# Nine groups of dummy transposes in TensorE's program, and the first weight transfers issued by ScalarE

**Profiler page.** The page is one execution under the profiler, slowest core; times in us unless marked ns, Lnnn a source line. Parts: engine busy times, 40 slices in busy tenths (PEclk is TensorE's granted clock), DMA queues, the critical chain, the costliest instruction groups (busy, mean ns, idle before and its releaser), DMA issues.

```text
span 782.9 us, 16007 instructions
## 1 busy us (share of the span) xinstructions
PE 730.5 (93%) x5616; PEld 530.7 (68%) x5616; DVE 506.9 (65%) x1620; ACT 456.6 (58%) x1250; POOL 147.5 (19%) x284
## 2 busy tenths in 40 slices
...
## 3 DMA queue, kind: packets, MB, share of 16 engines
...
## 4 chain that ended last, share of the span: by engine, by line
PE 81%; DVE 12%; ACT 3%; issue 2%; SPq 1%; POOL 1%; DMA 0%; POOLq 0%; DVEq 0%; ACTq 0%
PE ring L1034 18%; PE ring L1042 8%; PE ring L1106 8%; PE scores L1060 8%; PE ring L1222 8%; PE ring L1132 8%; DVE maxima L799 6%; PE scores L1083 5%; PE ring L1021 4%; PE scores L1098 4%; PE ring L1202 3%; PE ring L1151 2%; PE ring L1126 2%; DVE acc L972 1%; ACT probsT L621 1%
## 5 line engine op out<-in xcount | busy, mean ns | idle before, releaser
L606 ACT ACTIVATE probs<-scores,neg_max 128x256 f32<-128x256 f32 x272 | 126.4, 480 | 35.8 <-DVE neg_max L789 26.9
L799 DVE TENSOR_REDUCE maxima<-scores 128x2 f32<-128x512 f32 x128 | 79.6, 684 | 52.3 <-PE scores L1083 52.2
L789 DVE TENSOR_REDUCE neg_max<-scores 128x2 f32<-128x512 f32 x136 | 90.9, 678 | 14.2 <-PE scores L1060 11.4
L621 ACT ACTIVATE probsT<-scores 128x512 f32<-128x512 f32 x128 | 67.1, 603 | 40.9 <-PE scores L1098 40.8
L1106 PE MATMUL ring<-ident,probs 128*128 128x128 f32 x544 | 80.0, 279 | 1.4 <-DVE probs L833 0.8
L1106 PEld LDWEIGHTS ring<-ident,probs 128*128 128x128 f32 x544 | 60.9, 141 | 23.1 <-issue 15.3
L1060 PE MATMUL scores<-k1T,q 64*128 64x256 f32 x512 | 69.8, 399 | 3.2 <-ACT probsT L621 2.4
L570 POOL COPY inv_wide<-inv 128x256 f32<-128x256 f32 x64 | 25.7, 402 | 238.6 <-DVE inv L824 207.0
L1132 PE MATMUL ring<-probsT,v 128*64 128x256 f32 x512 | 69.4, 392 | 0.0
L673 ACT ACTIVATE hT<-ring,b 128x256 f32<-128x256 f32 x128 | 54.2, 483 | 25.4 <-PE ring L1034 25.3
L1222 PE MATMUL ring<-w,hT 128*128 128x128 f32 x512 | 68.0, 280 | 0.0
...
## 6 DMA issues: line engine op xcount, KB each, us to landing
...
```

Source lines behind the costliest of these rows:

```text
L606: ins = nc.scalar.activation(probs[:, g, a, t, :], score_bank[plan.banks[exp]][:, t, :], ACT.Exp, bias=neg_max[:, g, a, t:t + 1], scale=1. ...
L621: nc.scalar.activation(turned_tile(("e0", h, n)), score_bank[h % PER][:], ACT.Exp, scale=1.0).then_inc(probs_ready, 1)
L789: nc.vector.tensor_reduce(neg_max[:, g, a, :], score_bank[plan.banks[exp]][:], axis=AXIS_X, op=ALU.max, negate=True).then_inc(max_ready, 1)
L799: nc.vector.tensor_reduce(maxima[:, r, :, at], score_bank[j][:], axis=AXIS_X, op=ALU.max, negate=True).then_inc(max_ready, 1)
```

**Starting point.**

| what | before |
|---|---|
| median of the runs | 780.87 us |
| profiled execution, time | 784.61 us |
| profiled execution, span | 782.9 us |
| TensorE matmul busy (PE) | 730.5 us, 93% of the span |
| VectorE, ScalarE busy | 506.9 us, 456.6 us |
| mean granted TensorE clock | 0.971 of full speed |
| chain that ended last | PE 81%, VectorE 12%, ScalarE 3% of the span |
| transposes of 128 x 128 at L1106 | 544, busy 80.0 us in all |

**Computes.**

```python
x = x + L0_xattn(layernorm(x), ctx)     # one head; both sides normalised; softmax(q k / sqrt(128)) v Wo
x = x + L0_ffn(layernorm(x))            # encoder layer: 16 heads of 8, then a mixture of 8 experts, top 2, relu, 256 hidden
x = x + L1_xattn(layernorm(x), ctx)     # 16 heads of 64
x = x + L1_ffn(layernorm(x))            # 8 experts of 64 hidden, top 2, gelu, and one shared expert
```

**Change tried.** A new job `warm:COUNT:k` issues COUNT transposes of the identity by itself into the ring bank that the next job will overwrite, after the wait that this next job would make for the bank. No engine reads their result. Six groups stand in `START` (30, 26, 24, 28, 6 and 8 transposes) and three in `END` (24, 20 and 6), 172 in all. TensorE's wait for the constants moves from its first job to its start. The 13 transfers of `early` are issued by ScalarE before its first job, no longer by SyncE behind the loads of the two sequences. A number of jobs also change places with a neighbour in all four lists, in `TURN` too.

```diff
 START["pe"]
-        ctxT:0:0 ctxnT:0:0 xT:0:0 v0x:0:0 k0x:0:0 q0x:0:0 sx:0:0 ctxT:0:1 ctxnT:0:1 tx:0:0 xT:0:1 vx:0:0 q0x:0:1 k0x:0:1 o0x:0:0 srcT:0:0 q0:0:0
+        ctxT:0:0 warm:30:0 ctxnT:0:0 xT:0:0 v0x:0:0 k0x:0:0 q0x:0:0 sx:0:0 ctxT:0:1 ctxnT:0:1 warm:26:1 tx:0:0 xT:0:1 vx:0:0 q0x:0:1 k0x:0:1 o0x:0:0
+        warm:24:2 srcT:0:0 q0:0:0 k0:0:0 v0:0:0 k1:0:0 q_scores:0:0 k1:1:0 v0x:0:1 mt:0:0 k_scores:0:0 k1:2:0 q_scores:1:0 v0o:0:0 k1:3:0 mt:1:0
...
+        sx:0:1 v0o:3:0 ot:3:0 o0nT:0:0 tx:0:1 o0:0:0 vx:0:1 v1:1:0 o0x:0:1 warm:28:3 srcT:0:1 x1T:0:0 q0:0:1 k0:0:1 gate0:0:0 h:2:0 v0:0:1
...
+        q_scores:2:1 y:1:0 h:7:0 h:6:0 h:5:0 ot:0:1 mt:2:1 y:4:0 v0o:1:1 k_scores:2:1 y:6:0 y:5:0 y:7:0 q_scores:3:1 ot:1:1 v0o:2:1 ctxnT:0:2
+        warm:6:4 mt:3:1 warm:8:5 k_scores:3:1 ot:2:1 ctxT:0:2 xaT:0:0 q1:0:0 q1:1:0 s1:0:0 v0o:3:1 q1:2:0 ot:3:1 q1:3:0 o0nT:0:1 s1:1:0 o0:0:1 ta:0:0
...
 END["pe"]
+        vo:3:-1 s1:7:-1 tb:5:-1 ta:6:-1 vo:4:-1 tb:6:-1 vo:5:-1 ta:7:-1 tb:7:-1 vo:6:-1 vo:7:-1 o1:0:-1 warm:24:0 xfT:0:-1 gate1:0:-1 f:2:-1 f:1:-1
+        f:0:-1 warm:20:1 w1T:0:-1 g:0:-1 g:1:-1 g:2:-1 g:3:-1 warm:6:2 shared:0:-1 wb1:0:-1""",
...
         def load_weights(sp):
-            for weights, loaded in ((early, w_l0x), (layer0, w_l0), (layer1, w_l1), (moe, w_moe), (ffn, w_ffn)):
+            for weights, loaded in ((layer0, w_l0), (layer1, w_l1), (moe, w_moe), (ffn, w_ffn)):
...
+                for to, of in early:
+                    act.dma_start(to, of).then_inc(w_l0x, 16)
                 run(SOFT, {"e1": e1_part, "ex": ex_part, "e0": e0_part, "ta": lambda p, n: turned_out(("ta", p, n), ("e1", 2 * p, n)),
...
             def _(pe):
                 opened = []
+                pe.wait_ge(made, MADE)
...
+                def warm_part(count, _):
+
+                    if len(opened) >= RING:
+                        pe.wait_ge(*was_read(*opened[-RING]))
+                    for _ in range(count):
+                        nc.tensor.transpose(ring[len(opened) % RING][:, 0:P], ident[:], ident[:])
...
                 def ctxT_part(_, n):
-                    if n == 0:
-                        pe.wait_ge(made, MADE)
                     pe.wait_ge(ctx_loaded[n % 2], 16 * (n // 2 + 1))
```

More of the change, by code:

```diff
@@ new lines @@
+        k_scores:1:0 q_scores:2:0 v0o:1:0 v1:0:0 mt:2:0 ot:1:0 k_scores:2:0 v1:3:0 ot:0:0 q_scores:3:0 v0o:2:0 v1:2:0 mt:3:0 k_scores:3:0 ot:2:0
+        sx:0:1 v0o:3:0 ot:3:0 o0nT:0:0 tx:0:1 o0:0:0 vx:0:1 v1:1:0 o0x:0:1 warm:28:3 srcT:0:1 x1T:0:0 q0:0:1 k0:0:1 gate0:0:0 h:2:0 v0:0:1
+        q_scores:0:1 h:1:0 h:0:0 h:3:0 mt:0:1 k_scores:0:1 q_scores:1:1 v0o:0:1 w0T:0:0 y:0:0 mt:1:1 h:4:0 k_scores:1:1 wb0:0:0 y:2:0 y:3:0
+        q_scores:2:1 y:1:0 h:7:0 h:6:0 h:5:0 ot:0:1 mt:2:1 y:4:0 v0o:1:1 k_scores:2:1 y:6:0 y:5:0 y:7:0 q_scores:3:1 ot:1:1 v0o:2:1 ctxnT:0:2
@@ new lines @@
+        warm:6:4 mt:3:1 warm:8:5 k_scores:3:1 ot:2:1 ctxT:0:2 xaT:0:0 q1:0:0 q1:1:0 s1:0:0 v0o:3:1 q1:2:0 ot:3:1 q1:3:0 o0nT:0:1 s1:1:0 o0:0:1 ta:0:0
+        v0x:0:2 k0x:0:2 xT:0:2 s1:2:0 tb:0:0 q0x:0:2 ta:1:0 x1T:0:1 s1:3:0 vo:0:0 tb:1:0 gate0:0:1 ta:2:0 h:0:1 sx:0:2 tb:2:0 vo:1:0 h:1:1 ta:3:0
+        h:2:1 tb:3:0 s1:4:0 vo:2:0 w0T:0:1 s1:5:0 vo:3:0 tx:0:2 y:0:1 h:4:1 ta:4:0 y:1:1 h:5:1 tb:4:0 ta:5:0 y:4:1 wb0:0:1 s1:6:0 s1:7:0 y:2:1 vx:0:2
+        ta:6:0 vo:4:0 o0x:0:2 tb:5:0 h:6:1 h:3:1 vo:5:0 tb:6:0 y:3:1 y:6:1 h:7:1 srcT:0:2 vo:6:0 k0:0:2 tb:7:0 q0:0:2 y:5:1 y:7:1 v0:0:2 ta:7:0""",
@@ L82 @@
     SOFT: """
-        ctxT:0:0 v0x:0:0 k0x:0:0 ctxT:0:1 ex:0:0 tx:0:0 srcT:0:0 k0x:0:1 k0:0:0 k1:1:0 k1:0:0 v0x:0:1 v0:0:0 e0:0:0 e0:1:0 e0:2:0 e0:3:0 v0o:0:0
+        ctxT:0:0 v0x:0:0 k0x:0:0 ctxT:0:1 ex:0:0 tx:0:0 srcT:0:0 k0x:0:1 k0:0:0 v0:0:0 k1:1:0 k1:0:0 v0x:0:1 e0:0:0 e0:1:0 e0:2:0 e0:3:0 v0o:0:0
         k1:3:0 k1:2:0 e0:4:0 e0:5:0 e0:6:0 e0:7:0 v1:0:0 v0o:1:0 e0:8:0 e0:9:0 e0:10:0 e0:11:0 v1:3:0 v1:2:0 v0o:2:0 e0:12:0 e0:13:0 e0:14:0 e0:15:0
@@ L86 @@
         h:4:0 e0:4:1 e0:5:1 e0:6:1 e0:7:1 h:7:0 h:6:0 h:5:0 e0:8:1 e0:9:1 v0o:1:1 e0:10:1 e0:11:1 v0o:2:1 e0:12:1 e0:13:1 e0:14:1 ctxT:0:2 xaT:0:0
[L87 to L89 removed]
+        q1:0:0 e0:15:1 v0o:3:1 q1:1:0 e1:0:0 q1:2:0 q1:3:0 o0nT:0:1 e1:1:0 ta:0:0 k0x:0:2 v0x:0:2 e1:2:0 e1:3:0 x1T:0:1 ta:1:0 e1:4:0 i1:0:0 e1:5:0
@@ L90 @@
+        ta:2:0 h:0:1 e1:6:0 i1:1:0 e1:7:0 h:1:1 ta:3:0 pick0:0:1 h:2:1 ex:0:2 i1:2:0 e1:8:0 e1:9:0 i1:3:0 tx:0:2 h:4:1 ta:4:0 e1:10:0 h:5:1 ta:5:0
+        e1:11:0 e1:12:0 e1:13:0 ta:6:0 i1:4:0 h:6:1 h:3:1 i1:5:0 e1:14:0 e1:15:0 h:7:1 srcT:0:2 i1:6:0 k0:0:2 v0:0:2 ta:7:0""",
     ELEM: """
-        moments_ctx:0:0 moments_x:0:0 normal_x:0:0 moments_m1:0:0 normal_ctx:0:0 ctxnT:0:0 normal_m1:0:0 moments_x:0:1 xT:0:0 q0x:0:0 moments_ctx:0:1
-        normal_x:0:1 mx:0:0 normal_ctx:0:1 moments_m1:0:1 dx:0:0 normal_m1:0:1 ctxnT:0:1 xT:0:1 vx:0:0 q0x:0:1 o0x:0:0 moments_src:0:0 normal_src:0:0
+        moments_ctx:0:0 moments_x:0:0 normal_x:0:0 moments_m1:0:0 normal_ctx:0:0 ctxnT:0:0 normal_m1:0:0 moments_x:0:1 xT:0:0 moments_ctx:0:1 q0x:0:0
@@ L93 @@
+        normal_x:0:1 normal_ctx:0:1 mx:0:0 moments_m1:0:1 dx:0:0 normal_m1:0:1 xT:0:1 ctxnT:0:1 vx:0:0 q0x:0:1 o0x:0:0 moments_src:0:0 normal_src:0:0
         q0:0:0 m0:0:0 m0:1:0 m0:2:0 m0:3:0 mt:0:0 m0:4:0 m0:5:0 m0:6:0 m0:7:0 mt:1:0 m0:8:0 m0:9:0 m0:10:0 m0:11:0 mt:2:0 ot:0:0 ot:1:0 m0:12:0
-        m0:13:0 m0:14:0 m0:15:0 mt:3:0 ot:2:0 mx:0:1 moments_ctx:0:2 dx:0:1 ot:3:0 o0:0:0 vx:0:1 moments_ln1:0:0 o0x:0:1 moments_src:0:1
-        moments_x:0:2 normal_src:0:1 finish_ln1:0:0 q0:0:1 m0:0:1 gate0:0:0 m0:1:1 m0:2:1 m0:3:1 mt:0:1 pick0:0:0 m0:4:1 m0:5:1 m0:6:1 m0:7:1
+        m0:13:0 m0:14:0 m0:15:0 mt:3:0 ot:2:0 mx:0:1 moments_ctx:0:2 dx:0:1 ot:3:0 moments_x:0:2 o0:0:0 vx:0:1 moments_ln1:0:0 o0x:0:1
@@ L96 @@
+        moments_src:0:1 normal_src:0:1 finish_ln1:0:0 q0:0:1 m0:0:1 gate0:0:0 m0:1:1 m0:2:1 m0:3:1 mt:0:1 pick0:0:0 m0:4:1 m0:5:1 m0:6:1 m0:7:1
         normal_x:0:2 mt:1:1 w0T:0:0 y:0:0 wb0:0:0 moments_m1:0:2 y:2:0 y:3:0 normal_m1:0:2 m0:8:1 y:1:0 m0:9:1 m0:10:1 m0:11:1 mt:2:1 y:4:0
         normal_ctx:0:2 ot:0:1 y:6:0 y:5:0 y:7:0 m0:12:1 m0:13:1 m0:14:1 m0:15:1 moments_ln2:0:0 mt:3:1 finish_ln2:0:0 moments_xa:0:0 ot:1:1 ctxnT:0:2
-        normal_xa:0:0 ot:2:1 m1:0:0 ot:3:1 m1:1:0 m1:2:0 o0:0:1 moments_ln1:0:1 xT:0:2 m1:3:0 r1:0:0 finish_ln1:0:1 tb:0:0 q0x:0:2 m1:4:0 r1:1:0
@@ L99 @@
-        m1:5:0 m1:6:0 m1:7:0 vo:0:0 r1:2:0 tb:1:0 gate0:0:1 tb:2:0 mx:0:2 vo:1:0 pick0:0:1 r1:3:0 m1:8:0 tb:3:0 dx:0:2 vo:2:0 m1:9:0 w0T:0:1 m1:10:0
-        vo:3:0 y:0:1 y:1:1 m1:11:0 y:4:1 wb0:0:1 tb:4:0 r1:4:0 m1:12:0 y:2:1 m1:13:0 vx:0:2 tb:5:0 r1:5:0 m1:14:0 vo:4:0 o0x:0:2 moments_src:0:2
+        normal_xa:0:0 ot:2:1 m1:0:0 ot:3:1 m1:1:0 m1:2:0 o0:0:1 moments_ln1:0:1 xT:0:2 m1:3:0 r1:0:0 finish_ln1:0:1 m1:4:0 tb:0:0 q0x:0:2 r1:1:0
+        m1:5:0 m1:6:0 vo:0:0 m1:7:0 r1:2:0 tb:1:0 gate0:0:1 tb:2:0 mx:0:2 vo:1:0 pick0:0:1 r1:3:0 m1:8:0 tb:3:0 m1:9:0 vo:2:0 dx:0:2 w0T:0:1 m1:10:0
@@ L101 @@
+        vo:3:0 y:0:1 y:1:1 m1:11:0 y:4:1 wb0:0:1 tb:4:0 r1:4:0 m1:12:0 y:2:1 m1:13:0 vx:0:2 r1:5:0 m1:14:0 vo:4:0 o0x:0:2 tb:5:0 moments_src:0:2
         normal_src:0:2 vo:5:0 m1:15:0 r1:6:0 tb:6:0 y:3:1 y:6:1 vo:6:0 tb:7:0 q0:0:2 y:5:1 r1:7:0 y:7:1 moments_ln2:0:1""",
     "pool": """
-        moments_x:0:0 moments_ctx:0:0 moments_m1:0:0 moments_x:0:1 moments_ctx:0:1 moments_m1:0:1 xb:0:0 moments_src:0:0 xb:0:1 masked_q:0:0 x1b:0:0
-        masked_q:1:0 masked_q:2:0 srcb:0:0 masked_q:3:0 moments_ln1:0:0 moments_src:0:1 moments_ctx:0:2 masked_q:0:1 srcb:0:1 masked_q:1:1
+        moments_x:0:0 moments_ctx:0:0 moments_m1:0:0 moments_x:0:1 moments_ctx:0:1 moments_m1:0:1 xb:0:0 moments_src:0:0 x1b:0:0 xb:0:1 masked_q:0:0
@@ L105 @@
+        masked_q:1:0 masked_q:2:0 masked_q:3:0 srcb:0:0 moments_ln1:0:0 moments_src:0:1 masked_q:0:1 moments_ctx:0:2 srcb:0:1 masked_q:1:1
         moments_x:0:2 masked_q:2:1 moments_m1:0:2 masked_q:3:1 moments_ln2:0:0 x1b:0:1 moments_xa:0:0 moments_ln1:0:1 x2b:0:0 r1:0:0 xb:0:2 r1:1:0
-        r1:2:0 r1:3:0 r1:4:0 r1:5:0 moments_src:0:2 r1:6:0 masked_q:0:2 masked_q:1:2 r1:7:0 masked_q:2:2 moments_ln2:0:1 masked_q:3:2 srcb:0:2
-        x1b:0:2""",
+        r1:2:0 r1:3:0 r1:4:0 r1:5:0 moments_src:0:2 r1:6:0 masked_q:0:2 masked_q:1:2 r1:7:0 masked_q:2:2 moments_ln2:0:1 masked_q:3:2 x1b:0:2
@@ L108 @@
+        srcb:0:2""",
 }
@@ L116 @@
-        gate0:0:0 h:0:0 sx:0:1 ta:2:-1 tb:2:-1 h:1:0 vo:1:-1 s1:4:-1 ta:3:-1 h:3:0 tb:3:-1 h:2:0 vo:2:-1 w0T:0:0 s1:5:-1 tx:0:1 vo:3:-1 ta:4:-1 y:0:0
-        h:4:0 y:1:0 y:2:0 s1:6:-1 s1:7:-1 wb0:0:0 ta:5:-1 vx:0:1 tb:4:-1 tb:5:-1 h:5:0 y:3:0 o0x:0:1 h:6:0 ta:6:-1 vo:4:-1 vo:5:-1 y:5:0 h:7:0
-        srcT:0:1 y:4:0 tb:6:-1 y:7:0 q0:0:1 y:6:0 tb:7:-1 k0:0:1 vo:6:-1 ta:7:-1 v0:0:1""",
+        q1:0:-1 q1:1:-1 q_scores:2:0 gate1:0:-2 f:1:-2 f:0:-2 mt:2:0 v0o:1:0 k_scores:2:0 ot:0:0 ot:1:0 q1:2:-1 v1:0:-1 q1:3:-1 q_scores:3:0 v0o:2:0
@@ new lines @@
+        f:2:-2 v1:2:-1 mt:3:0 v1:3:-1 k_scores:3:0 g:0:-2 g:1:-2 ot:2:0 ctxnT:0:1 s1:0:-1 v0o:3:0 w1T:0:-2 v1:1:-1 ot:3:0 g:2:-2 g:3:-2 ctxT:0:1
```

(43 more changed lines are left out.)

45 lines of the change are left out of this document (17 added, 28 removed).

**Outcome.** New time over old: 0.9909, so faster.

| what | before | after |
|---|---|---|
| median of the runs | 780.89 us (6 runs, 780.27 to 784.62) | 773.48 us (6 runs, 770.80 to 779.68) |
| ratio | | 0.9909, interval 0.9885 to 0.9933 |
| profiled execution, time / span | 784.61 / 782.9 us | 775.33 / 773.5 us |
| mean granted clock, profiled execution | 0.971 | 0.987 |
| PE busy | 730.5 us | 736.3 us |

The kernel is 7.4 us faster. The ratios here leave out runs that lie more than 1.5% above the fastest of their own kernel, which are five runs of the two experiments with the old order throughout and one of the kernel before, while the medians and ranges hold them.

A forecast was written before the change was run, and what follows sets the result against it. TensorE was taken to bound the long middle, with gains in the first 130 us and last 20: 7.6 (clock) + 1.5 (weights) - 3 (dummies) = 6 us off, plus 1 us from smaller slow stretches: 774 us, range 766 to 781.

The forecast's parts named there:

- The clock's term: Slow stretches behind the src wait and at 80, 125 and 765 us: dummies save 41% of 18.6 us, 7.6 us.
- 1 us for smaller stretches: Slow stretches smaller than the four counted: 1 us more off.
- 3 us of cost: Dummies' cost in the sum: perhaps 2 us for the group of 26, about 1 us for the other groups.
- The stretch behind src: About 5 us of half-clock work behind the 3.52 us wait for src; 41% goes if dummies keep the clock up.
- The last stretch: Slow stretch at 765 us with 4.12 us of TensorE work, of which 41% goes if dummies keep the clock up.
- Only the order of neighbouring jobs changes; I expect nothing there: The long middle, bound by TensorE: reordering neighbouring jobs brings nothing.
- The first weights: At the start, where the chain waits until 11.5 us: last weights some 2 us sooner, about 1.5 us kept.
- The group of 26: Takes 3.8 us where the wait is 0.76 us: up to 3 us lost, perhaps 2 after the next wait.
- The other groups: Dummy groups besides the 24 fitting the src wait and the 26: about 1 us lost in all.

**Why the prediction was right in its time and not in all of its steps.**

**The main cause.** The dummies bring TensorE to the full clock and hold it there in stretches of the first 140 us in which it otherwise ran at half. Without them, all else as in the change, the kernel took 779.98 us; with them 773.48 us. That is 6.5 us of the 7.4 us gained, and the intervals of the two ratios to the kernel before (0.9957 to 1.0007 and 0.9885 to 0.9933) don't overlap. The profiles of these two kernels, one of each, show where it comes from, in us between turns on TensorE (a turn is its transpose of a tile; src is the normalised input of the encoder layer):

| stretch | without dummies | with | difference |
|---|---|---|---|
| start to the turn of the normalised x | 11.84 | 11.60 | -0.24 |
| to the first turn of src | 18.08 | 14.35 | -3.73 |
| to the second turn of src | 48.62 | 49.38 | +0.76 |
| to the turn of the maxima ahead of the group of 8 | 40.71 | 36.08 | -4.63 |
| to the first turn of the wide attention's inverses | 22.47 | 23.64 | +1.17 |
| to the last output product | 615.18 | 615.08 | -0.10 |
| to the end | 23.70 | 23.37 | -0.33 |

In the second row the four score matmuls took 2.08 us without dummies, as in the kernel before, and 1.13 us with them. In the fourth the windows at 80 and 95 us were at 0.50 of full speed without dummies and at 1.00 with them.

**The clock's term, 7.6 us: right in its mechanism, wrong in its places.** It was 41% of TensorE's work in four stretches: behind the wait for src, and at 80, 125 and 765 us. The 6.5 us are what is left after the dummies' own cost; the prediction's terms for the dummies, 7.6 us and 1 us for smaller stretches less 3 us of cost, make 5.6 us. That the two come close is in good part luck. The first 25 us, in which the 3.7 us of the second row were gained, weren't counted: the granted clock reads 1.00 there in the kernel before, although its matmuls took twice their later time (2.08 us, and 1.03 us for the same form at 145 us). The stretches at 95 us (0.51, 5.00 us of work) and 120 us (0.54, 3.41 us) weren't named; 1 us was put down for all smaller ones. The stretch behind src gave nothing: from 25 to 30 us the clock still had 0.71, four matmuls took 1.58 us (1.91 us before, 1.13 us at full speed), and it fell again at 45 to 50 us (0.76) and 65 to 70 us (0.81). The last stretch, counted with 1.7 us, gave 0.3 us. What the clock gave back before the dummies' cost no run shows by itself.

The group of 24 ahead of src kept the clock in the three profiles with TensorE's old order of the first turns, where TensorE then waited 0.90 us for src (1.00 from 25 to 35 us), and not in the four with the new order and this group, where it waited 1.32 us (0.71 to 0.89 from 25 to 30 us). No run changed that wait alone.

**"Only the order of neighbouring jobs changes; I expect nothing there": wrong, and the sum rested on it.** It was said of the middle turns, and the new order of the first two turns wasn't weighed at all. More than neighbours change places: in the middle turns GpSimd's `xb:0:1` goes from eleventh to first. In the middle the order gave 1.7 us: between the first turn of the wide attention's inverses and the last output product lie 616.76 us before and 615.08 us after, 615.18 us with the new order and no dummies, and 616.70 us with the new order in the first two turns only. The order as a whole decides whether the dummies pay: the same dummies and the same early weights in the old order throughout took 781.41 us (773.46 to 788.73; ratio 0.9950 to 1.0024), with the clock at 0.978 or less in six of ten runs, or four of the eight that the ratio keeps. With the first two turns in the new order the clock was 0.982 or more in all ten runs, and the time 777.41 us (0.9909 to 0.9970). These two intervals overlap, so that it is likely, not shown, that the first two turns are where the order holds the clock. Nor does the new order always hold it: one of the six runs of the change had 0.977. Of the 3.9 us left to the change, the middle's order explains 1.7 us; the rest goes with a somewhat higher clock, and as the intervals of the two ratios overlap it may be chance. Which exchange of jobs does it is open: VectorE's new list alone gave 780.14 us. So the order, taken for nothing, was a condition of the sum's largest term.

**The first weights, 2 us sooner and 1.5 us kept: too large.** They were issued 2.0 us sooner, but the last took 3.94 us instead of 2.98 us to land, and the chain gained 1.0 us. Without dummies even that was gone by 30 us: the first turn of src began at 29.92 us, as against 29.86 us before the change. With the dummies kept and the weights put back on SyncE the kernel took 776.83 us, 3.3 us more; its profile was about 1 us behind, at the turn of the normalised x (12.65 against 11.60 us) as at that of the inverses (136.11 against 135.05 us), and the rest is open.

**The group of 26, up to 3 us lost and 2 in the sum: far too large.** It took 3.00 us and not 3.8, and ended at 18.44 us, when VectorE had finished at 17.79 us what the next job reads: about 0.6 us. The wait of 0.76 us taken from the profile was that of a slow chain in the old order. With the full clock and both turns of the second context one behind the other, TensorE reached it sooner. In the kernel without dummies, that wait was 1.84 us.

**The other groups, 1 us in all: too small.** The group of 8 ahead of the second sequence's last shifted scores alone cost about 2 us: it waited 3.74 us for a ring bank that VectorE freed late, and held up scores that need no such bank. Without it the same stretch was 2.15 us shorter, and the kernel took 770.19 us (769.30 to 776.43). The group of 20 in the tail held the turn of the gate's weights until 763.33 us, when VectorE had delivered them at 762.23 us, and so the expert's matmuls behind it, whose input ScalarE had ready at 762.51 us, until 763.64 us; that about 1 us is lost there is only read from the trace.

So the time of 773.48 us came within 0.5 us of the forecast by errors that cancelled: too much for the weights and the group of 26, nothing for the middle's order and the first 25 us, too little for the groups of 8 and 20.

The Trainium skill, in "TensorE: Matmul & The Clock Gate", Part 1, says that TensorE's clock is halved by default and that activity releases it. The windows at 80 and 95 us, at 0.50 without dummies and at 1.00 with them, agree; the stretch behind the group ahead of src, which fell to 0.71 right after 2.78 us of dummies, does not.
